# Relative attention of a two-layer model: one pass over the scores through a ring in SBUF, with the projection inside

### Which function is being tuned?

```python
dots = jnp.einsum('bhid,bhjd->bhij', q, k) * SCALE
dist = jnp.clip(seq[None, :] - seq[:, None], -MAX_POS, MAX_POS) + MAX_POS   # MAX_POS = 10
bias = conv[:, dist]
attn = jax.nn.softmax(dots + bias[None], axis=-1)
out = jnp.einsum('bhij,bhjd->bhid', attn, v)
out = out.transpose(0, 2, 1, 3).reshape(b, n, h * dv)
return out @ W_out + b_out          # added to x, as is the feed-forward
```

### What does the change do?

The 8 heads are taken in pairs, and the work is cut into 32 units (batch, head pair, chunk of 512 queries) of 8 pairs of key tiles each, 256 pairs in all, fully unrolled. Scores are made once, copied by ScalarE to one of 12 slots of a ring in SBUF; VectorE keeps a running maximum over the slots. At the end of a unit the maximum over keys is found by eight transposes and a reduction and spread over the partitions by a matmul with ones. Ten pairs behind, VectorE subtracts it in the slot, ScalarE takes the exp in place, GpSimd adds the slot to the total, and TensorE multiplies it by the values. The unit's output is normalized, projected and subtracted (with the sign folded in) from `X` in the same stage. The tables for the second set of scores, the output's way through DRAM and the second `project_out` go.

```diff
-STEP0, NSTEP = 12, 28
+STEP0, NSTEP = 1, 6
...
-        @block.scalar
-        def _(act):
-            act.wait_ge(base_done, 1)
-            act.activation(wide[:, 0], base[:, 0].rearrange("t h (j a) -> t h j a", a=1).broadcast_to([NT, NH, NT, P]), ACT.Copy).then_inc(widened, 1)
...
-            sp.dma_start(BH.rearrange("h t k -> t h k"), wide[:, 0].rearrange("t h j k -> t h (j k)")).then_inc(stored, 16)
-            sp.dma_start(BM.rearrange("h t k -> t h k"), wide[:, 1].rearrange("t h j k -> t h (j k)")).then_inc(stored, 16)
...
-            sp.dma_start(BQ.rearrange("h p w -> p h w"), band[:, 0]).then_inc(stored, 16)
...
-def relative_attention(nc, c, QA1, KA1, V1, BQ, BK, TO, BH, BM, FARS, Y1):
+def relative_attention(nc, c, QA1, KA1, V1, BK, TO, FARS, X, w_out, b_out):
...
+    NT = T // P
+    NHP = NH // 2
+    PAIRS = NT // 2
+    NU = NB * NHP * 4
+    NI = NU * PAIRS
+    RING, LAG = 12, 10
...
+        ring = sb("a1_ring", [P, RING, 2, 2 * CHUNK])
+        m = sb("a1_m", [P, 2, 2 * CHUNK])
+        shift = sb("a1_shift", [P, 2, 2 * CHUNK])
+        total = sb("a1_total", [P, 2, 2 * CHUNK])
...
+        t_ps = ps("a1_t_ps", [P, 2, 2 * CHUNK])
+        turn_ps = ps("a1_turn_ps", [P, 2 * CHUNK])
+        pv_ps = ps("a1_pv_ps", [P, 2, CHUNK])
...
+            pool.wait_ge(b_loaded, 16)
+            pool.tensor_tensor(X[:], X[:], bias_row[:].rearrange("p (a n) -> p a n", a=1).broadcast_to([P, NB * NT, D]), ALU.add).then_inc(biased, 1)
+            for k in range(NI):
+                u, j = divmod(k, PAIRS)
+                pool.wait_ge(exp_done, k + 1)
+                if j == 0:
+                    hold(pool, c)
+                    after(pool, total_ready, u)
+                    pool.tensor_copy(total[:], ring[:, k % RING]).then_inc(added, 1)
+                else:
+                    hold(pool, c)
+                    pool.wait_ge(added, k)
+                    pool.tensor_tensor(total[:], total[:], ring[:, k % RING], ALU.add).then_inc(added, 1)
         @block.scalar
         def _(act):
+            def copy_scores(i, s):
+                act.wait_ge(t_ready[s], i + 1)
+                if s == 0:
+                    after(act, pv_done, i - RING + 1)
+                    after(act, added, i - RING + 1)
+                act.activation(ring[:, i % RING, s], t_ps[:, s], ACT.Copy).then_inc(t_copied[s], 1)
+            def copy_shift(u):
+                act.wait_ge(shift_spread, u + 1)
+                after(act, shifted, PAIRS * (u - 1))
+                act.activation(shift[:, u % 2], turn_ps[:], ACT.Copy).then_inc(shift_copied, 1)
+            def exponential(k):
+                act.wait_ge(shifted, k + 1)
+                act.activation(ring[:, k % RING], ring[:, k % RING], ACT.Exp).then_inc(exp_done, 1)
+            def invert_totals(u):
+                act.wait_ge(total_ready, u + 1)
+                after(act, y_set, u)
+                act.activation(recip[:], turn_ps[:, 0:CHUNK], ACT.Ln).then_inc(log_done, 1)
+                act.wait_ge(log_done, u + 1)
+                act.activation(recip[:], recip[:], ACT.Exp, scale=-1.0).then_inc(recip_set, 1)
+            for i in range(NI + 24):
+                if i < NI:
+                    copy_scores(i, 0)
+                    copy_scores(i, 1)
+                for u in units_at(i, 9):
+                    copy_shift(u)
+                if 0 <= i - LAG < NI:
+                    exponential(i - LAG)
+                for u in units_at(i, 19):
+                    invert_totals(u)
         @block.tensor
         def _(pe):
+            def scores(i, s):
+                u, j = divmod(i, PAIRS)
+                g, p, q4, J = group(u), heads(u), u % 4, 2 * j + s
+                if j == 0 and s == 0:
+                    pe.wait_ge(q_loaded[u % 2], (u // 2 + 1) * 16)
+                    if q4 == 0:
+                        pe.wait_ge(k_loaded[g % 2], (g // 2 + 1) * 16)
+                after(pe, t_copied[s], i)
+                near = list(pieces(J * P - BAND, J * P + P + BAND, q4 * CHUNK, (q4 + 1) * CHUNK))
+                out = lambda h, a=0, b=CHUNK: t_ps[:, s, h * CHUNK + a:h * CHUNK + b]
+                for h in range(2):
+                    pe.matmul(out(h), kg[own(h), g % 2, J * P:(J + 1) * P], qg[own(h), u % 2, :], start=True, stop=False)
+                for h in range(2):
+                    for lo, hi in near:
+                        off, q0 = J * P - BAND, q4 * CHUNK
+                        pe.matmul(out(h, lo - q0, hi - q0), c.ident[:], bk[:, 2 * p + h, lo - off:hi - off], start=False, stop=False)
+                for h in range(2):
+                    r, step = row(2 * p + h), min(max(J - 4 * q4, -1), 4) + 1
+                    last = pe.matmul(out(h), xk[r:r + XR, (2 * p + h) // 4, step, :], xq[r:r + XR, :], start=False, stop=True)
+                last.then_inc(t_ready[s], 1)
+            def turn_maxima(u):
+                pe.wait_ge(m_steps, PAIRS * (u + 1))
+                after(pe, x_added, u - 1)
+                for n in range(8):
+                    last = pe.transpose(turn_ps[:, n * P:(n + 1) * P], m[:, 0, n * P:(n + 1) * P], c.ident[:])
+                last.then_inc(m_turned, 1)
+            def spread_shift(u):
+                pe.wait_ge(diag_set, u + 1)
+                for h in range(2):
+                    last = pe.matmul(turn_ps[:, h * CHUNK:(h + 1) * CHUNK], c.ones[:], m[:, 1, h * CHUNK:(h + 1) * CHUNK], start=True, stop=True)
+                last.then_inc(shift_spread, 1)
+            def product(k):
+                u, j = divmod(k, PAIRS)
+                g = group(u)
+                pe.wait_ge(exp_done, k + 1)
+                if j == 0:
+                    after(pe, y_set, u - 1)
+                    pe.wait_ge(v_loaded[g % 2], (g // 2 + 1) * 16)
+                for s in range(2):
+                    for h in range(2):
+                        r = 32 * (2 * s + h)
+                        last = pe.matmul(pv_ps[r:r + 32, u % 2, :], vg[:, g % 2, 2 * j + s, h, :], ring[:, k % RING, s, h * CHUNK:(h + 1) * CHUNK],
+                                         start=(j == 0), stop=(j == PAIRS - 1), tile_position=(0, r))
+                last.then_inc(pv_done, 1)
+            def totals(u):
+                pe.wait_ge(added, PAIRS * (u + 1))
+                after(pe, shift_copied, min(u + 2, NU))
+                for s in range(2):
+                    for r in range(4):
+                        h = r % 2
+                        last = pe.matmul(turn_ps[32 * r:32 * r + 32, 0:CHUNK], c.ones[:, 0:32], total[:, s, h * CHUNK:(h + 1) * CHUNK],
+                                         start=(s == 0), stop=(s == 1), tile_position=(0, 32 * r))
+                last.then_inc(total_ready, 1)
+            def project(u):
+                if u == 0:
+                    pe.wait_ge(w_loaded, 32)
+                pe.wait_ge(y_set, u + 1)
+                for t in range(4):
+                    last = pe.matmul(turn_ps[:, t * D:(t + 1) * D], yT[:, t * P:(t + 1) * P], wo[:, heads(u), :], start=True, stop=True)
+                last.then_inc(o_ready, 1)
             pe.wait_ge(far_wide, 1)
+            pe.wait_ge(fixed_loaded, 13 * 16)
+            for i in range(NI + 24):
+                if i < NI:
+                    scores(i, 0)
+                    scores(i, 1)
+                for u in units_at(i, 8):
+                    turn_maxima(u)
+                for u in units_at(i, 9):
+                    spread_shift(u)
+                for u in units_at(i, 19):
+                    totals(u)
+                for u in units_at(i, 21):
+                    project(u)
+                if 0 <= i - LAG - 1 < NI:
+                    product(i - LAG - 1)
         @block.vector
         def _(dve):
+            def maximum(i):
+                u, j = divmod(i, PAIRS)
+                if j == 0:
+                    return
+                for s in range(2):
+                    dve.wait_ge(t_copied[s], i + 1)
+                if j == 1:
+                    after(dve, shift_spread, u)
+                    after(dve, m_steps, PAIRS * u)
+                    dve.tensor_tensor(m[:], ring[:, (i - 1) % RING], ring[:, i % RING], ALU.max).then_inc(m_steps, 1)
+                else:
+                    dve.wait_ge(m_steps, PAIRS * u + j - 1)
+                    dve.tensor_tensor(m[:], m[:], ring[:, i % RING], ALU.max).then_inc(m_steps, 1)
+                if j == PAIRS - 1:
+                    dve.wait_ge(m_steps, PAIRS * u + PAIRS - 1)
+                    dve.tensor_tensor(m[:, 0], m[:, 0], m[:, 1], ALU.max).then_inc(m_steps, 1)
+            def shift_diagonal(u):
+                dve.wait_ge(m_turned, u + 1)
+                dve.tensor_reduce(top[:], turn_ps[:].rearrange("p (n k) -> p n k", k=P), AX.X, ALU.max).then_inc(m_reduced, 1)
+                dve.wait_ge(m_reduced, u + 1)
+                dve.tensor_tensor(m[:, 1].rearrange("p (n q) -> p n q", q=P), c.ident[:].rearrange("p (a q) -> p a q", a=1).broadcast_to([P, 8, P]),
```

(153 more changed lines are left out.)

335 lines of the change are left out of this document (33 added, 302 removed).

### What does the profiler show before the change?

The page is one execution under the profiler, slowest core; times in us unless marked ns, Lnnn a source line. Parts: engine busy times, 40 slices in busy tenths (PEclk is TensorE's granted clock), DMA queues, the critical chain, the costliest instruction groups (busy, mean ns, idle before and its releaser), DMA issues. The chain is left out here.

```text
span 6051.3 us, 66497 instructions
## 1 busy us (share of the span) xinstructions
PE 4127.8 (68%) x18153; PEld 1751.8 (29%) x18153; DVE 3237.2 (53%) x7188; ACT 2562.9 (42%) x3585; POOL 2220.9 (37%) x1117
## 2 busy tenths in 40 slices
PE   4335655356532777776777849568988986989986
PEld 2224434244321211112111234123333332333333
DVE  4337757668674666865677830225454425444440
ACT  1017659278571446463454622332332332333332
POOL 0031211111113335352344520204655672666665
PEclk9667777678765678786687879789999998999998
DMA  4631121221213323112322114220000001000001
GB/s 172 237 110 57 69 77 55 100 81 54 78 52 114 77 79 104 46 39 66 97 62 68 31 60 174 66 69 4 8 11 10 8 3 61 6 17 6 6 8 60
DMA packets 236349, 378.16 MB, mean 62 GB/s; under 512 B 36652, under 2 KB 181260, under 8 KB 224988
## 3 DMA queue, kind: packets, MB, share of 16 engines
q1 hardware_dynamic: 209276, 243.80, 13.6%
q0 software_dynamic: 24128, 129.62, 6.0%
q10 hardware_dynamic: 2592, 0.59, 0.0%
HBM read 236.69 MB, written 136.67 MB: 62 GB/s over the span
## 5 line engine op out<-in xcount | busy, mean ns | idle before, releaser
L1847 POOL TENSOR_TENSOR a_total<-a_total,a_probs 128x2048 f32<-128x2048 f32 x240 | 1101.5, 4590 | 559.5 <-ACT a_probs L1891 553.3
L2039 DVE TENSOR_REDUCE a_part_max<-a_max_ps 128x1 f32<-128x512 f32 x1024 | 677.7, 688 | 615.6 <-PE a_max_ps L1933 320.5
L1107 POOL TENSOR_TENSOR a_probs<-a_probs,a_FFT 128x1024 f32<-128x1024 f32 (+1 forms) x320 | 653.8, 2044 | 922.2 <-ACT a_probs L1172 921.4
L1891 ACT ACTIVATE a_probs<-a_t_ps 128x1024 f32<-128x1024 f32 x512 | 495.8, 1020 | 1069.8 <-PE a_t_ps L1957 983.6
L1306 DVE CUSTOM_DVE_ANT_0 a_trash<-a_max_ps,a_FF 128x512 f32<-128x512 f32 (+3 forms) x1280 | 733.5, 607 | 202.8 <-PE a_max_ps L1211 174.2
L1211 PE MATMUL a_max_ps<-a_kg,a_qg 96*128 96x512 bf16 (+3 forms) x1280 | 520.9, 445 | 294.8 <-DVE a_part_max L1306 178.9
L1951 PE MATMUL a_t_ps<-a_qg,a_kg 64*128 64x512 f32 x2048 | 536.1, 643 | 51.0 <-ACT a_probs L1891 40.2
L1191 ACT ACTIVATE a_probs<-a_probs 128x2048 f32<-128x2048 f32 (+1 forms) x320 | 528.0, 1651 | 26.7 <-ACT a_nmT L1164 20.8
L1932 PE MATMUL a_max_ps<-a_ks,a_qs 128*128 128x512 bf16 x1024 | 400.7, 391 | 164.0 <-DVE a_part_max L2039 96.0
L1232 PE MATMUL a_t_ps<-a_qg,a_kg 99*128 99x512 bf16 (+3 forms) x1280 | 408.4, 421 | 113.4 <-DMA a_qg<-a_nmT 99.5
L1353 DVE TENSOR_TENSOR a_probs<-a_t_ps,a_FFT 128x1024 f32<-128x1024 f32 (+1 forms) x320 | 339.6, 1061 | 258.8 <-PE a_t_ps L1232 258.1
(11 more groups left out here) (299 smaller groups left out, 5670.9 us busy)
## 6 DMA issues: line engine op xcount, KB each, us to landing
a_qg<-QS SPq DMA_DIRECT2D x32, 384.0 KB, 9.2
a_kg<-KS SPq DMA_DIRECT2D x8, 1536.0 KB, 14.2
a_vg<-V SPq DMA_DIRECT2D x12, 1024.0 KB, 12.8
a_kg<-KS SPq DMA_DIRECT2D x8, 1152.0 KB, 7.8
XT<-l_ln_xt SPq DMA_DIRECT2D x16, 512.0 KB, 2.6
p_xt<-XT POOLq DMA_DIRECT2D x16, 512.0 KB, 4.6
V<-p_v SPq DMA_DIRECT2D x8, 1024.0 KB, 6.0
l_o_y<-Y SPq DMA_DIRECT2D x16, 512.0 KB, 3.8
```

The lines of the kernel that those rows point to most:

```text
L1107: pool.tensor_tensor(out, out, FFT[:, J:J + 1, c0:CHUNK].broadcast_to([P, 2, CHUNK - c0]), ALU.subtract).then_inc(t_added[1], 1)
L1847: pool.tensor_tensor(total[:], total[:], probs[:, J % 2], ALU.add).then_inc(added, 1)
L1891: act.activation(probs[:, J % 2, hs, :], t_ps[:, hs, :], ACT.Exp).then_inc(exp_done, 1)
L2039: dve.tensor_reduce(part_max[:, h * 4 + t, ch:ch + 1], max_ps[:, k % 2, :], AX.X, ALU.max).then_inc(max_done, 1)
```

### How fast was the old version?

| what | value |
| --- | --- |
| median time | 6056.27 us |
| profiled execution: its time, its span | 6052.82 us, 6051.3 us |
| busy in the span | PE 4127.8, DVE 3237.2, ACT 2562.9, POOL 2220.9 us |
| `bias_operands`, in the timeline | 3784 to 3834 us |
| `relative_attention`, in the timeline | 4022 to 5971 us |
| `project_out` of the second layer, in the timeline | 5971 to 6037 us |
| 4400 to 5000 us: PE, DVE, ACT, POOL busy | 524.9, 247.0, 206.4, 388.4 us |
| 4400 to 5000 us: granted PE clock | 0.95 and 0.96 |
| 4400 to 5000 us: ACT `probs` waits for PE `t_ps` | 328.3 us |
| exp from PSUM, 128x1024 | 1020 ns each |
| four f32 score matmuls (64 rows, 512 columns) | 2.0 us |

### Did it help?

Change in run time: +4.5%.

The changed kernel takes 6328.03 us (median of four runs, 6325.21 to 6342.79) where the kernel before takes 6058.81 us in the runs beside it: a ratio of 1.0448, 95% interval 1.0424 to 1.0472. It is 4.5% slower.

A forecast was written before the change was run, and what follows sets the result against it. VectorE and GpSimd, their times adding, were taken to bound the attention stage: 32 units of 70.8 us plus some 55 us make 2321 us for 1949. 6056 + 372 - 66 - 28 = 6334 us; predicted 6330, range 6240 to 6450 us.

The forecast's parts named there:

- That operands in SBUF exclude GpSimd: Relative-attention stage: VectorE and GpSimd don't overlap on SBUF operands, so their times add; a 1.22 us subtraction had taken 4.65.
- The sum of a unit: Per unit of eight pairs: 37.4 us on VectorE plus 33.4 us on GpSimd, together 70.8 us.
- The stage: Relative-attention stage: 32 units make 2266 us, plus some 55 us for the ring, 2321 us where it took 1949.
- Filling and emptying the ring: Start and end of the relative-attention stage: some 55 us on top of the 32 units.
- The parts that go: Separate output projection goes, 66 us; operand stage loses its widening and half its stores, about 28 us.
- That TensorE would stop mattering: Relative-attention stage: second scores, split operands and output turn leave TensorE, which then needs some 4.5 us per pair.
- TensorE's load: Relative-attention stage, per pair of key tiles: TensorE needs some 4.5 us, ScalarE's two copies and exp below 4 us.
- The other side: Exclusion only partial; VectorE's own load, 37.4 + 4 us a unit, gives a kernel near 5400 us; faster had chance 0.08.
- The in-between case: Ring's slack of two pairs adds idle time at each hand-over; kernel near 6450 us; no separate chance given.

### Why was the prediction right?

The main cause of the slowdown is that VectorE's passes with all operands in SBUF and GpSimd's additions over SBUF don't run at the same time, and the change put two such passes beside every addition, so that the stage took 2311 us in place of 1951. With GpSimd's additions cut to 16 of 1024 columns the kernel fell from 6328 to 5489 us and the passes from 4.3 and 3.9 us to 2.3; with the additions moved to VectorE whole, it took 5896 us, although VectorE did 8 operations more in each of the 32 units (a unit is one batch, pair of heads and chunk of 512 queries, with eight pairs of key tiles).

- **That operands in SBUF exclude GpSimd.** The prediction took it from a subtraction of 1.22 us that had lasted 4.65 us beside an addition, and from a small product held for 14.01 us by a GpSimd copy. Right: in the changed kernel subtractions last up to 6.6 us, 4.4 of GpSimd's addition and 2.2 of their own, and a pass with one operand in PSUM ran its 1.21 us beside an addition of 4.52 us. With the running maximum read from PSUM, all 384 of its half passes took 1.205 to 1.223 us. This is also what the Trainium skill says in "SBUF — State Buffer", section "Who interferes with whom": a VectorE instruction with two inputs in SBUF contends with a GpSimd instruction that reads SBUF, the lock on the shared ports is exclusive, and the order of issue decides who waits. The trace agrees: with the maximum read from PSUM, a subtraction of 2.2 us issued 0.07 us behind an addition of 4.5 us lasted 6.59 us.
- **The sum of a unit**, 37.4 us of VectorE (15 passes of 2.29 us and 3.0 us of smaller ones) and 33.4 us of GpSimd, 70.8 us: 70.5 us measured. Single passes follow each other every 2.20 us, not 2.29, so VectorE's share is some 36 us, and a microsecond at the unit's ends makes up for it.
- **The stage**, 2321 us: 2311 us measured. Filling and emptying the ring, 55 us by an estimate for which the prediction gave no row, took some 54 (2311 less 32 units). **The parts that go**: the projection's 66 us, and 27 us of the bias tables where 28 were forecast. The untouched stages ended 7 us later, which had no term.
- **That TensorE would stop mattering.** It was freed of the second scores and idled: 213 to 219 of 300 us busy at a granted clock of 0.76 to 0.79, where the stage had run at 0.95 and 0.96 before. With the narrow additions it did its work for the same slots at 0.97 and was then the busiest engine, 278 of 300 us at 44.3 us a unit. VectorE, which needs its scores, idled less than 2 of 300 us in the changed kernel; so the low clock went with TensorE's waiting and did not set the time. TensorE's load was under-estimated: 4.5 us a pair of key tiles were forecast and some 5.2 needed in that run, and 4.4 in place of under 4 for ScalarE. It had no effect, as VectorE and GpSimd took 8.8 us a pair.
- **The other side**, passes that overlap and a kernel near 5400 us: the 5489 us with GpSimd's additions cut to 16 columns show about what that would have been, with TensorE (278 of 300 us busy) ahead of VectorE (272), where the prediction had VectorE's own load set it.
- **The in-between case**, idle hand-overs from a ring with only two pairs of slack: not there, as VectorE idled less than 2 of 300 us. Running nine pairs behind the scores in place of ten, with a slack of three pairs, made the kernel slower, 6372 us, as the first subtraction of a unit then waited 5.4 us for its maxima to come back from TensorE.
- **What the sum did not tell.** The prediction let a sum of operations stand for the time and had no order in it. A chain of subtraction (2.2), exp (2.2 with its signals) and addition (4.5) takes 8.8 us a pair as well, as the exp is as long as the maximum that runs beside it. It shows when the maximum is taken out of the sum: reading it from PSUM left the kernel at 6339 us, where the sum alone had some 5860 (5800 to 5920). Only with the addition one pair later as well did a pair fall to 6.87 us and the kernel to 6084 us; the later addition alone gave 6310 us. The prediction did not know of this second limit, but its time does not rest on it, as the sum alone still held the kernel at 6310 us; a forecast of a repair from the same sum was wrong by some 480 us.

### What carries over to other kernels?

Before work is shared between VectorE and GpSimd, look at where the operands lie. If VectorE would read two operands from SBUF while GpSimd adds or copies there, add their times; here an addition that takes GpSimd 4.5 us costs VectorE 4.4 us and would have cost 2.2 us done there (6328 and 5896 us for the whole kernel). An engine that is busy 99% of a stage may be waiting inside its instructions: compare the mean of a group with the shortest of the same shape, and look for the one that holds it before moving work away. Where a sum of exclusive times fits, look also for a chain of the same length through a third engine, as taking one away then shows nothing.

### What did the runs show of the hardware?

The order of issue decides who waits, down to 0.07 us: with the maximum read from PSUM, a subtraction issued at 5042.18 us behind an addition of 5042.11 us lost 4.4 us. The exclusion also holds for very small operations: where GpSimd added only 16 of 1024 columns, its additions of 128x32 elements took from 0.25 to 2.4 us, depending on VectorE. GpSimd's copy of 2048 elements, 1.89 us alone, took up to 4.0 us in the changed kernel. With one VectorE operand in PSUM no pass was held: in the changed kernel the 32 passes that subtract the projected output from `X` took 1.205 to 1.221 us each.
